# Causal attention of two heads at a time: scores on row halves of TensorE, keys placed for both, and one explicit order of the work

## What was changed

The steps become one written list, `ORDER`, which all engines walk; E is a pair of exponential pieces, A a multiplication by the values, S the copy of a unit's sums, H the high part of the second half, B the bias, R the roots and C the counts of the router. The maxima of a unit go over both heads in turn, two pieces (and two banks of the ring) at a time; their two matmuls use rows 0 to 63 and 64 to 127. The scores for the exponentials do the same. `kT` has one tile for each pair of heads, so that there are two K slots in each half instead of four. The list moves maxima ahead of exponentials and interleaves the ends and starts of units. In Z the queries are placed before the wait for the maxima instead of after it.

```diff
-MAX_PIECES = [[(h, i, s0, min(s0 + SPAN, (i + 1) * P)) for h in (HP * p, HP * p + 1) for i in range(f * ST, (f + 1) * ST)
-               for s0 in range(0, (i + 1) * P, SPAN)] for f, p in UNITS]
+MAX_PIECES = [[(h, i, s0, min(s0 + SPAN, (i + 1) * P)) for i in range(f * ST, (f + 1) * ST) for s0 in range(0, (i + 1) * P, SPAN)
+               for h in (HP * p, HP * p + 1)] for f, p in UNITS]
...
-def schedule():
...
+ORDER = [(token[0], int(token[1]), int(token[2:])) for token in """
+    X00 X01 P00 P01 X10 X11 P10 K00 Q00 Q01 M00 M01 K01 H10 M02 P11 M03 V00 M10 Z00
+    M11 M12 E00 Q10 K10 M13 E01 K11 M20 E02 Z01 M21 E03 M22 E04 M23 A00 E05 M24 Q11
+    E06 M25 M26 A01 E07 B00 S00 M27 V10 M30 Z10 A02 M31 E08 M32 S01 A03 M33 E09 Y00
+    E010 M34 A04 E011 M35 Y01 E012 M36 M37 E013 A05 U00 E014 Z11 E015 A06 E016 O00 S02 R00
+    A07 E017 O01 E018 Y10 C00 E019 A08 E020 W00 E021 A09 E022 W01 E023 A010 A011 S03 Y11 U10
+    O10 O11 W10 W11
+    """.split()]
...
-        kT = sb("kT", [P, NKV, S], F32R)
+        kT = sb("kT", [P, HP, S], F32R)
...
                 if s1 == (i + 1) * P:
-                    no = DIAGONAL_MAXIMA.index((u, n))
-                    if no >= 2:
+                    earlier = [slot for slot in DIAGONAL_MAXIMA[:DIAGONAL_MAXIMA.index((u, n))] if slot[1] % HP == n % HP]
+                    if earlier:
 
-                        dve.wait_ge(ring_dve, taken_before(("M", *DIAGONAL_MAXIMA[no - 2]), False) + 1)
+                        dve.wait_ge(ring_dve, taken_before(("M", *earlier[-1]), False) + 1)
...
-            for m in range(-1, NE + 1):
-                for kind, a, b in SCHEDULE[m]:
+            for kind, a, b in ORDER:
...
                 if kind == "Z":
+                    place(dst, b, half_rows(a), False)
                     pe.wait_ge(max_step, 2 * (UNITS.index((a, b)) + 1))
-                    place(dst, b, half_rows(a), False)
...
-                    last = nc.tensor.matmul(dst[:, 0:s1 - s0], qT_front[:, p, i * P:(i + 1) * P], kT[:, h, s0:s1], start=True, stop=True)
...
+            def max_pair(u, n):
+
+                _, i, s0, s1 = MAX_PIECES[u][n]
+                f, p = UNITS[u]
+                if n == 0:
+                    pe.wait_ge(ring_act, taken_with([("Q", f, p), ("K", f, p)], True))
+                banks = [bank_of(("M", u, n + k)) for k in range(HP)]
+                for k, dst in enumerate(banks):
+                    rows = slice(k * PART, (k + 1) * PART)
+                    last = nc.tensor.matmul(dst[:, 0:s1 - s0], qT_front[rows, p, i * P:(i + 1) * P], kT[rows, p, s0:s1], start=True, stop=True)
+                last.then_inc(ring_filled, HP)
...
-            def exp_piece(m):
-                u, h, j, n0, n1 = PIECES[m]
+            def exp_pair(t):
+                first = HP * t
+                u, _, j, n0, n1 = PIECES[first]
                 f, p = UNITS[u]
-                if m == FIRST_OF[u]:
+                if first == FIRST_OF[u]:
                     pe.wait_ge(ring_act, taken_before(("Z", f, p), True) + 1)
-                if m >= SCORE_BANKS:
-                    pe.wait_ge(exp_done, m - SCORE_BANKS + 1)
-                dst = ps_b[m % SCORE_BANKS]
-                nc.tensor.matmul(dst[:, 0:n1 - n0], kT[:, h, j * P:(j + 1) * P], qT[:, p, n0:n1], start=True, stop=True)\
-                    .then_inc(scores_ready, 1)
+                if t:
+                    pe.wait_ge(exp_done, first + HP - SCORE_BANKS)
+                for k in range(HP):
+                    rows = slice(k * PART, (k + 1) * PART)
+                    last = nc.tensor.matmul(ps_b[(first + k) % SCORE_BANKS][:, 0:n1 - n0], kT[rows, p, j * P:(j + 1) * P], qT[rows, p, n0:n1],
+                                            start=True, stop=True)
+                last.then_inc(scores_ready, HP)
...
-            sel[k, HP + h, 0, [up + e, up + PART - DA + e]] = 1
-            sel[k, HP + h, 1, up + DA + e] = 1
-        key_ones[up + MAX_ROW:up + MAX_ROW + 2, h % HP] = 1
+            sel[k, HP + h // HP, 0, [up + e, up + PART - DA + e]] = 1
+            sel[k, HP + h // HP, 1, up + DA + e] = 1
+        key_ones[up + MAX_ROW:up + MAX_ROW + 2, 0] = 1
```

More of the change, by code:

```diff
@@ L1510 @@
 NQUADS = NE // QUAD
-RING, LAG = 3 * QUAD, 6
+RING = 3 * QUAD
 SCORE_BANKS = 3
@@ L1557 @@
-SCHEDULE = schedule()
-RING_SLOTS = [s for m in range(-1, NE + 1) for s in SCHEDULE[m]]
+ORDER = [(token[0], int(token[1]), int(token[2:])) for token in """
[6 more added lines that the diff above has]
+    """.split()]
@@ L1559, with slots_of_token, taken_with @@
+def slots_of_token(kind, a, b):
+    return [(kind, a, HP * b + i) for i in range(HP)] if kind == "M" else [(kind, a, b)]
+RING_SLOTS = [slot for token in ORDER if token[0] in "XPVKQMZYUOW" for slot in slots_of_token(*token)]
 SLOT_NO = {s: n for n, s in enumerate(RING_SLOTS)}
 BY_ACT, NBANKS = "XKQZUW", 4
-SUMS_AT = [min(last + LAG - 1, NE) for last in LAST_OF]
 def taken_before(slot, by_act):
     return sum((s[0] in BY_ACT) == by_act for s in RING_SLOTS[:SLOT_NO[slot]])
+def taken_with(slots, by_act):
+    return max(taken_before(slot, by_act) for slot in slots) + 1
@@ L1590, in __init__ @@
         self.rope = sb("rope", [P, 2, S])
-        self.sel = sb("sel", [P, 2 * (HP + NKV), P], F32R)
-        self.key_ones = sb("key_ones", [P, HP])
+        self.sel = sb("sel", [P, 2 * 2 * HP, P], F32R)
+        self.key_ones = sb("key_ones", [P, 1])
         self.add_parts = sb("add_parts", [P, 2 * AUG])
@@ L1605, in __init__ @@
         self.bq_raw = sb("bq_raw", [CKV, 2, QG], until=until_ready)
-        self.sel_in = sb("sel_in", [P, 2 * (HP + NKV), P], until=until_ready)
+        self.sel_in = sb("sel_in", [P, 2 * 2 * HP, P], until=until_ready)
         self.stats_ready = sem("stats_ready")
@@ L1690, in causal_attention @@
         xnT = sb("xnT", [P, DK, S])
-        max_scrap = sb("max_scrap", [P, 2, SPAN], BF16)
         turned_a = sb("turned_a", [P, S])
@@ L1696, in causal_attention @@
         rot_lo = sb("rot_lo", [P, S], F32R)
-        kT = sb("kT", [P, NKV, S], F32R)
+        kT = sb("kT", [P, HP, S], F32R)
+        max_scrap = sb("max_scrap", [P, 2, SPAN], BF16)
         qT_front = sb("qT_front", [P, HP, S], F32R)
@@ L1780, in maximum @@
                 dve.wait_ge(ring_filled, SLOT_NO[slot] + 1)
+                if (u, n) == (0, 0):
+                    dve.wait_ge(w.ready, w.READY)
                 dst, src = w.part_max[:, h, i, s0 // SPAN:s0 // SPAN + 1], ps_f[SLOT_NO[slot] % NBANKS][:, 0:s1 - s0]
                 if s1 == (i + 1) * P:
-                    no = DIAGONAL_MAXIMA.index((u, n))
-                    if no >= 2:
-                        dve.wait_ge(ring_dve, taken_before(("M", *DIAGONAL_MAXIMA[no - 2]), False) + 1)
-                    nc.vector.tensor_tensor_reduce(max_scrap[:, no % 2, 0:s1 - s0], src, w.later[:, SPAN - (s1 - s0):SPAN], 1.0, -3e38,
+                    earlier = [slot for slot in DIAGONAL_MAXIMA[:DIAGONAL_MAXIMA.index((u, n))] if slot[1] % HP == n % HP]
+                    if earlier:
+                        dve.wait_ge(ring_dve, taken_before(("M", *earlier[-1]), False) + 1)
+                    nc.vector.tensor_tensor_reduce(max_scrap[:, h % HP, 0:s1 - s0], src, w.later[:, SPAN - (s1 - s0):SPAN], 1.0, -3e38,
                                                    ALU.add, ALU.max, dst).then_inc(ring_dve, 1)
@@ L1835, in _ @@
             layernorm(1, range(ST // 2))
-            for m in range(-1, NE + 1):
-                for kind, a, b in SCHEDULE[m]:
[L1838 to L1858, removed]
+            for kind, a, b in ORDER:
+                if kind == "P":
+                    if (a, b) == (0, 1):
+                        layernorm(1, range(ST // 2, ST))
+                    rotate(a, b)
+                if kind == "V":
+                    dve.wait_ge(w.ready, w.READY)
+                    values(a)
+                if kind == "M":
+                    for k in range(HP):
+                        maximum(a, HP * b + k)
+                if kind == "Y":
+                    normalise(a, b)
+                if kind == "O" and a == 0:
+                    add_output(b)
+                    dve.wait_ge(ring_dve, taken_before((kind, a, b), False) + 1)
+                    router.statistics(dve, b, dot_scraps)
+                if kind == "O" and a == 1:
+                    slot = (kind, a, b)
+                    dve.wait_ge(ring_filled, SLOT_NO[slot] + 1)
+                    router.statistics(dve, 2 + b, dot_scraps, [ps_f[SLOT_NO[slot] % NBANKS][:, n * D:(n + 1) * D] for n in range(2)])
+                if kind == "C":
                     count(0)
@@ L1888, in _ @@
             pool.wait_ge(w.weights_in, w.WEIGHTS * 16)
[L1889 to L1893, removed]
+            for kind, a, b in ORDER:
+                if (kind, a, b) == ("P", 1, 1):
+                    rotate_second_half()
+                if kind == "E":
+                    for m in range(HP * b, HP * b + HP):
+                        if DIAGONAL[m]:
```

(76 more changed lines are left out.)

## The program it belongs to

```python
x = L0_attn_a_x                                   # (4, 1024, 256)
x = x + attn_a(layernorm(x), ...)                 # linear attention, 16 heads of 128
x = x + ffn(layernorm(x), ...)                    # top-k rows through a small FFN
x = x + attn_b(layernorm(x), ...)                 # the change acts here
x = x + ffn(layernorm(x), ...)

def attn_b(x, Wq, bq, Wk, bk, Wv, bv, Wo, bo):    # N_Q = 16, N_KV = 4, d = 16
    q = rope((x @ Wq + bq).reshape(B, T, N_Q, d).transpose(0, 2, 1, 3))
    k = rope((x @ Wk + bk).reshape(B, T, N_KV, d).transpose(0, 2, 1, 3))
    v = (x @ Wv + bv).reshape(B, T, N_KV, d).transpose(0, 2, 1, 3)
    scores = jnp.einsum('bhgnd,bhsd->bhns', q.reshape(B, N_KV, g, T, d), k) / sqrt(d)
    att = jax.nn.softmax(jnp.where(mask, scores, -jnp.inf), axis=-1)   # causal mask
    y = jnp.einsum('bhns,bhsd->bhnd', att, v)
    return y.transpose(0, 2, 1, 3).reshape(B, T, C // g) @ Wo + bo
```

## Baseline

| | |
|---|---|
| median of 3 runs | 364.91 us (364.24 to 365.44) |
| the profiled execution, its own time | 364.54 us |
| its span in the profile, slowest core | 362.8 us (cores: 360.4 to 362.8) |
| granted TensorE clock, mean of each core | 0.992 to 0.997 |
| PE / DVE / ACT / POOL busy | 95% / 72% / 57% / 50% |
| chain that ended last | PE 77%, DVE 11%, ACT 4%, issue 4% |

### Its profile

The page is one execution under the profiler, slowest core; times in us unless marked ns, Lnnn a source line. Parts: engine busy times, 40 slices in busy tenths (PEclk is TensorE's granted clock), DMA queues, the critical chain, the costliest instruction groups (busy, mean ns, idle before and its releaser), DMA issues.

```text
span 362.8 us, 6327 instructions; the slowest of 8 cores (360.4 to 362.8 us)
## 1 busy us (share of the span) xinstructions
PE 344.8 (95%) x2086; PEld 257.0 (71%) x2086; DVE 260.8 (72%) x659; ACT 208.2 (57%) x446; POOL 182.4 (50%) x211
## 2 busy tenths in 40 slices
PE   7999999999999999999999999999899899988986
PEld 7876878777777878778777767766765565644655
DVE  3796886787696777776786798877765586772763
ACT  1697776466655565676466667374234547473553
POOL 3378476547666448466638677564210425232520
PEclk9999999999999999999999999999999899999998
DMA  7981102005402001000000000007300000000002
GB/s 161 294 252 42 59 0 52 24 0 150 147 0 74 0 0 60 1 1 2 2 0 0 3 0 2 2 1 218 102 0 0 1 2 0 3 1 0 2 2 58
DMA packets 9381, 15.57 MB, mean 43 GB/s; under 512 B 2563, under 2 KB 6276, under 8 KB 9222
## 3 DMA queue, kind: packets, MB, share of 16 engines
q1 hardware_dynamic: 8806, 14.92, 14.4%
q10 hardware_dynamic: 544, 0.26, 0.2%
HBM read 14.65 MB, written 0.52 MB: 42 GB/s over the span
## 4 chain that ended last, share of the span: by engine, by line
PE 77%; DVE 11%; ACT 4%; issue 4%; POOL 1%; DMA 1%; SPq 0%; DVEq 0%; POOLq 0%; ACTq 0%
PE proj L1004 16%; PE ps_w L1115 12%; PE ps_o L1076 7%; PE ps_s L1055 7%; PE ps_o L1070 7%; PE ps_u L1089 5%; PE ps_y_c L2098 2%; PE ps_f_c L2030 2%; PE ps_b_c L2074 2%; PE ps_f_c L2010 2%; DVE qT L592 1%; DMA x_sb<-in_x 1%; DVE max_scrap_c L1787 1%; PE ps_f_c L2041 1%; DVE qT L614 1%
## 5 line engine op out<-in xcount | busy, mean ns | idle before, releaser
L920 POOL TENSOR_TENSOR swapped<-swapped,sin_sb 128x512 f32<-128x512 f32 x40 | 53.2, 1335 | 36.5 <-ACT swapped L796 36.5
L944 POOL TENSOR_TENSOR v_dec_lo<-v_dec,v_dec_hi 128x512 fp32r<-128x512 f32 x28 | 36.3, 1296 | 37.4 <-ACT v_dec_hi L831 37.0
L1004 PE MATMUL proj<-xnT_hi,wkq_hi 128*128 128x512 f32 x74 | 43.2, 584 | 0.1
L934 POOL TENSOR_TENSOR q_dec<-qT,outer_sb 128x512 f32<-128x512 f32 x28 | 41.0, 1463 | 4.1 <-DVE qT L592 2.5
L795 ACT ACTIVATE swapped<-proj 64x512 f32<-64x512 f32 x37 | 22.0, 596 | 25.3 <-PE proj L1004 25.2
L820 ACT ACTIVATE v_dec<-v_rows,vdecay_sb 128x128 f32<-128x128 f32 x112 | 35.6, 389 | 0.3
L840 ACT ACTIVATE oT_hi<-ps_o 128x512 fp32r<-128x512 f32 x28 | 16.7, 595 | 32.6 <-PE ps_o L1076 32.6
L592 DVE TENSOR_TENSOR qT<-qT,swapped 128x512 f32<-128x512 f32 x32 | 32.9, 1048 | 1.5 <-POOL swapped L920 1.4
L1055 PE MATMUL ps_s<-qT,kT 128*128 128x512 f32 x64 | 33.3, 602 | 0.7 <-DVE qT L592 0.6
L634 DVE TENSOR_TENSOR oT_lo<-ps_o,oT_hi 128x512 fp32r<-128x512 f32 x28 | 19.3, 690 | 18.9 <-ACT oT_hi L840 18.9
L1076 PE MATMUL ps_o<-scores,v_rows 128*128 128x512 f32 x64 | 32.8, 594 | 0.0
(11 more groups left out here) (330 smaller groups left out, 864.5 us busy)
## 6 DMA issues: line engine op xcount, KB each, us to landing
raw_wo<-in_wo SPq DMA_DIRECT2D x4, 512.0 KB, 4.0
w<-in_w SPq DMA_DIRECT2D x2, 1024.0 KB
raw_kq<-in_wkq SPq DMA_DIRECT2D x3, 640.0 KB, 4.3
x_sb<-in_x SPq DMA_DIRECT2D x4, 256.0 KB, 6.5
rope_c<-in_a_rope SPq DMA_DIRECT2D x1, 1024.0 KB, 8.2
decay_sb<-in_decay SPq DMA_DIRECT2D x1, 768.0 KB, 11.2
outer_sb<-in_outer SPq DMA_DIRECT2D x1, 768.0 KB, 14.2
sel_in_c<-in_a_sel SPq DMA_DIRECT2D x1, 768.0 KB, 7.8
```

The source lines that it names most:

```text
L920: nc.gpsimd.tensor_tensor(swapped[:, r % NSWAP, :], swapped[:, r % NSWAP, :], sin[:, f * HALF:(f + 1) * HALF], ALU.mult)\
L934: nc.gpsimd.tensor_tensor(q_dec[:, s % 2, :, :], qT[:, f, :, i * P:(i + 1) * P], outer[:, g * GROUP:(g + 1) * GROUP, :], ALU.mult).then_in ...
L944: nc.gpsimd.tensor_tensor(v_dec_lo[:, n % 2, :], v_dec[:, n % 2, :], v_dec_hi[:, n % 2, :].bitcast(F32), ALU.subtract)\
L1004: last = nc.tensor.matmul(dst, lhs(k, a), rhs(k, b), start=i == 0, stop=i == len(PRODUCTS) - 1)
```

## A guess before measuring

TensorE's queue was taken as the bound: 8.3 us from row halves plus 1.8 us from keys gives 10.1 us, about 60% of it reaching the end, 365 - 6 = 359 us; predicted 359.3 us, range 354.5 to 364.8.

## Measured

Faster: a run takes 3.3% less time than it did.

The changed kernel took 352.94 us (median, 352.67 to 353.04) against 364.91 us: 12.0 us less, a ratio of 0.967 (95% interval 0.9655 to 0.9689). The forecast was 359.3 us with a range from 354.5 to 364.8, so the direction was right and the size was half of what came.

The account below looks back on a forecast made before the run.

Parts of the forecast that it names:

- The bound: Where the change acts, 274 to 332 us, TensorE sets the pace: busy 52.3 of 58 us, VectorE only 39.0 us.
- The saving in the queue: Score matmuls and key placements: 8.3 us plus 1.8 us, so 10.1 us less in TensorE's queue.
- 8.3 us for the halves: Both kinds of scores: row halves running side by side save 36 x 0.23 = 8.3 us together.
- 1.8 us for eight matmuls that place keys: Key placements: four of two 512-column matmuls each go, saving 8 x 0.23 = 1.8 us of TensorE's queue.
- nothing for the order: New order of steps: counted only as covering TensorE's added waits for maxima, as a pair needs two free banks of four.
- 60% of the queue's 10.1 us: End of the kernel: about 60% of TensorE's 10.1 us saving reaches it, 6 us.
- the clock's fall in the kernel before: Over the 41.4 us of the maxima: the stretch at 0.79 already lost TensorE 0.04 x 41.4 = 1.7 us.
- The rival: Scores and maxima: poor overlap saves only 1.8 us, bank waits lower the clock, about 370 us; chance of slower 0.16.

## Review

### Why the gain was twice the forecast

**The main cause.** The gain of 12.0 us is made of three parts, together 11.8 us, measured one after the other on the way from the kernel before to the changed one. Two heads' score matmuls running side by side on TensorE's row halves gave 6.8 us: with both matmuls of each pair put on the same half the attention, the stretch in which the two kernels differ, took 63.1 us instead of 56.3. The order gave 3.7 us at full clock: with the new order alone, each head's scores over all 128 rows, the attention took 63.2 us against 66.9 in the kernel before. With it TensorE was idle for 3.8 us of this stretch in place of 6.5. And 1.3 us came from a fall of the clock that no longer happens: four cores of the kernel before, the slowest among them, took 68.2 us instead of 66.9, and with spare matmuls in its longest wait that stretch of the kernel before took 66.9 to 67.0 us on every core.

**The bound was read rightly.** The forecast said that TensorE's queue sets the pace. With the scores for the maxima alone put back on one half the attention took 59.5 us, about midway between 56.3 and 63.1, so each of the two kinds of scores, which have as many columns as each other, gives back about half.

**The saving in the queue was near in sum and wrong in its parts.** The forecast took 8.3 us for the halves, by 0.23 us for each 512 columns, and 1.8 us for eight matmuls that place keys. A pair of 512 columns takes 0.73 us on one half and 0.50 us on two, so the 0.23 us is there. The keys' 1.8 us is not: the new order with four key placements in each half took 63.2 us, and the same with two, on 64-row matmuls, 63.1, with TensorE busy for 59.5 and for 60.5 us. Their saving is used up where matmuls over 64 rows and over 128 follow each other. In the changed kernel the next matmul starts 0.34 us behind a placement that follows a 64-row pair, and 0.23 us behind one that follows its own form:

```profile
282.26 0.50 PE L1979 MATMUL ps_f_c<-rot_hi_c,sel_c 128*128 128x512 f32 x1
282.60 0.39 PE L1980 MATMUL ps_f_c<-rot_lo_c,sel_c 128*128 128x512 f32 x1
282.83 0.39 PE L1979 MATMUL ps_f_c<-rot_hi_c,sel_c 128*128 128x512 f32 x1
```

The Trainium skill, TensorEngine Tiling (Array Packing), section Key Properties, says that a change of the tiling mode drains TensorE; the 0.11 us between the two steps above agrees with it. Counted in the timelines of this stretch, the form, that is the rows and columns of the array in use, changes 55 times with the scores on 64 rows and 25 times with the order alone. At 0.1 us each, 30 more changes are 3 us by estimate, less the 1.8 us of the keys 1.2 us, and the busy time rose by 1.0 us.

**The step that failed: nothing for the order.** The forecast took 60% of the queue's 10.1 us. The halves and keys brought 6.9 us of it, 68%, which is near what was said, though in part by luck: the halves gave 6.8 of their 8.3 us and the keys next to nothing of their 1.8. But the order was priced at no more than covering the waits that pairs of banks would add, and it brought 3.7 us by itself and the 1.3 us of the clock, 5.0 us that the sum did not have. The rows for it were there: the forecast itself read the clock's fall in the kernel before as a loss, and gave nothing for its going. In the kernel before TensorE stood idle for 6.5 of the 66.9 us, the longest time for 1.39 us; VectorE waited for TensorE ahead of its maxima (12.1 us in all) although it was the engine on which TensorE waited in turn. In the changed kernel the idle time of TensorE is 3.1 us, though its work is 7.2 us less (53.2 against 60.4 us busy), and 7.2 + 3.4 = 10.6 us is the whole difference at full clock.

**The rival was real, but the change had been made against it.** The forecast's strongest way to a slower kernel was that the halves overlap poorly and that waits of the pairs let the clock fall. The halves overlapped, 0.50 us for a pair in place of 0.73. But with the halves put into the old order the clock did fall: TensorE was idle for 11.0 of 66.5 us on the best core, the clock fell on all eight, the attention took up to 77.6 us and the kernel 379.1 to 398.4 us where the kernel before took about 370.7 on the same chip. And in the changed kernel, moving only four steps, so that TensorE waits at each seam for VectorE's maxima before it has the next unit's work, made it 380.0 us instead of 352.9: behind an idle 1.53 us the granted clock stood at 0.50 for 19 us. Spare matmuls in these four waits brought it back to 362.8 us. So the order and the halves are not two gains to be added: the halves take work out of TensorE's queue, and an order that has other work ready at the seams turns this into time. In the old order they gave 0.4 us on the best core; with the 1.3 us taken off that a fall of the same length cost in the kernel before, 1.7 us by estimate, against 6.9 in the new order. Whether the walk by pairs, which waits for two free banks, would lose time in the old order without halves too was not run.

### What to carry to other kernels

When a change takes work from an engine that is the limit, ask of the new order at each seam what the engine does while it waits for the partner that it feeds; the same saving was worth 6.9 us with work ready there and, by estimate at a held clock, 1.7 us without. Price a change of order by the idle time of the limiting engine in the stage, summed over the view of waits, and read every granted clock below 1.00 in single microseconds and on every core: 0.79 over 8 us was half speed for 3.4 us on four cores, and it set the slowest one. A pair of matmuls of 512 columns on two row halves of 64 took 0.50 us from start to end, as one such matmul over 128 rows does behind a change of form; the 0.1 us at each change to another form eats small savings.

### What the runs showed of the hardware

- Granted clock: an idle time of 1.4 to 1.5 us of TensorE was followed by the lower level of 1.2 GHz (0.50) for 3.4 us in one kernel and for 19 us, at 92% busy, in another; in the first only four of eight cores fell with the same idle time, in the second all eight. With spare matmuls in the same places all eight cores kept 1.00 in the first kernel and two of eight in the second. The Trainium skill, TensorE: Matmul & The Clock Gate, section What's actually happening, says that the gate has only these two levels for activity; five single microseconds behind the idle time (0.71, 0.50, 0.50, 0.58, 1.00) agree, and no trace shows another level in the attention. Ahead of it, on another chip of the same kind, cores stood at 0.81 for up to 15 us at a time.
- Row halves: two matmuls of 64 rows by 512 columns take 0.50 us from start to end on different halves and 0.73 us on the same one. From the start of such a pair to the start of the next matmul it was 0.34 us in the changed kernel where another pair followed (303.39 to 303.73 us) and 0.43 us where a matmul over 128 rows followed (315.12 to 315.55 us).
